# A graph network in one kernel: rings of four in the first edge stage, two window bases fewer in the attention loop, two setup casts on another engine

## The chip, the cores and the metric

One core of one Trainium2 chip. The metric is the time of one execution in device microseconds (us), as the median of several runs. Engines are called by their short names: PE (TensorE), PEld (its weight loads), DVE (VectorE), ACT (ScalarE), POOL (GpSimd), SP (SyncE, which issues most of the plain transfers).

## The reference

The graph has 3,125 nodes and 103,125 edges (50,000 random pairs in both directions, and a loop at every node), sorted by destination. Four layers stand one after another, each wrapped as `x = layernorm(x + layer(x))`:

```
L0: h = x @ W_node; a score per edge from h[src], h[dst] and edge_attr_16;
    softmax over the edges of a node, out[dst] += h[src] * attn, plus h, layer norm
L1: three steps of feat = feat - segment_sum((feat * d)[src], dst) * d, and their weighted sum
L2: for l in range(3):
        m = relu(concat([x[src], edge_attr]) @ msg_W[l] + msg_b[l])
        x_new = l2norm(relu(concat([segment_sum(m, dst) / cnt, x]) @ agg_W[l] + agg_b[l]))
        if l < 2: edge_attr = relu(concat([x_new[src], x_new[dst], edge_attr]) @ edge_W[l] + edge_b[l])
L3: propagation over the same edges, without new weights
```

`edge_attr` of the third layer has 64 columns and is 26 MB in all; what is computed for each edge is a product with a 64x64 matrix, plus a row of a node table at `src`, a relu, and a sum over the edges of a destination.

## The kernel before

**Tiles.** `CH` = 512 edges form a tile (128 partitions, `J` = 4 edges in each), 202 tiles in all. Since the edges are sorted, all destinations of a tile lie in a window of `W` = 20 nodes; the base of each tile's window stands in `base_cur`. Nodes come in `S.NB` = 25 blocks of 128.

**Stages**, one after another, in microseconds from the start of the profiled span: setup and first projection to 117, the attention loop 117 to 1221 (`attention_phase`, 202 tiles), node update and the products of the first propagation 1221 to 1490, the first edge stage (`edge_phase`, tag A) 1490 to 2307, the second edge stage (tag B) 2364 to 3237, the third (tag C) 3304 to 4178, then the last propagation.

**How an edge stage is ordered.** `pipeline` writes the work of each engine as a software pipeline. For every slot s it calls a list of pairs (lag, step), and a step with lag k then works on tile s-k. Rounds of R slots form a hardware loop, with some rounds written out ahead and behind, so the buffers of a ring can be told by `q`, the slot's place in its round. Semaphores count tiles, so an engine's order is fixed and only its waits move.

**The first edge stage** is called with `counts` and `parts`, which gives it R = 5 before:

- POOL, `gather`: four indirect DMAs for each tile, each fetching 128 rows of 64 values of the node table at the indices in `index`. It waits until the tile R-1 earlier has been added (`msg_pre`) and skips tiles for which `by_product(q)` holds.
- **Tiles by product**: the tile with q = R-1 isn't gathered. Its rows come as a product with one-hot matrices. DVE's `compare` writes 25 one-hot blocks `e_hot`, a part of them in every slot (the list `cuts`), PE's `pick` multiplies each of the 25 with the node table split in three bf16 parts (4 products of 192 columns for a block, 100 for a round), and DVE's `collect` sums the parts into `e_rows` of q = R-1. The first picks of the next round overwrite the same PSUM banks and so wait for `collected`. `sources` on PE spreads the next such tile's source numbers.
- PE, slot by slot: `turn` (two transposes of the edge features), `pick`, `scatter` (sum over the window, 4 products), `messages` (2 products), `turn_counts`, and `sources` once in a round.
- DVE: `collect` (once in a round), `add_message` (adds the gathered rows), `add` (adds the window's sums to `acc`), `build` (the one-hot of destinations), `compare`. At the start of each round `WindowBases.load` reads the bases of the round and of `back` tiles ahead of it into registers by one load.
- ACT: `take_index`, `evacuate`, `relu_message`, and with counts `widen_counts` and `keep_counts`. `take_index` of tile t waits for the landing of the rows of tile t-R.
- **Counts**: a 3200 x 3200 matrix of edge counts is transposed on the side. In each of the first 25 rounds ACT widens 25 blocks of 128 x 128 to bf16, PE turns them against the identity, ACT narrows them to bytes and SP stores them; `group(q)` says which of the 25 blocks a slot takes. From round 25 on (`unturned` is false) this work is gone.

**The attention loop** has rings of ten; its DVE steps work on tiles up to eight slots back, and `WindowBases` is made there with `back` = R = 10, so a round's load reads 20 values.

**Setup**: DVE converts the indices and makes `src_h`, a f16 copy of all source numbers less half the node count, and two casts of the identity; ACT issues the loads of the weights. Both are done ahead of the first projection, in which ACT copies `xT` for the first time.

Of the kernel before, what the change touches and what calls it, by code (L numbers as in the profile page):

```python
# [6 lines left out]
ALU = mybir.AluOpType  # L7
ACT = mybir.ActivationFunctionType
AX = mybir.AxisListType
P = 128  # L10
J = 4
# [31 lines left out]
def later(t, ring):  # L43

    return not (isinstance(t, int) and t < ring)
# [90 lines left out]
def phase_semaphores(nc, ctx, tag=""):  # L136

    taken = []

    def sem(name):  # L140
        taken.append(nc.alloc_semaphore(name=name + tag))
        return taken[-1]

    def close():
        nc.clear_and_free_semaphores(taken)
        nc.all_engine_barrier()  # L146
    ctx.callback(close)
    return sem
# [7 lines left out]
def setup_phase(nc, S, G, x, src, dst, copies):  # L156
# [6 lines left out]
    TB = -(-S.T // P)  # L163
    with ExitStack() as ctx:
        sb = lambda name, shape, dt: ctx.enter_context(nc.sbuf_tensor(name, shape, dt))
        sem = phase_semaphores(nc, ctx)
# [7 lines left out]
        src_f, dst_f = G.src_f[:, 0:S.T, :], sb("dst_f", [P, S.T, J], F32)  # L174
# [2 lines left out]
        ps_top, ps_count, ps_base = (ctx.enter_context(nc.psum_tensor(n, [P, 512], F32)) for n in ("ps_top", "ps_count", "ps_base"))  # L177
        idx_clear, idx_in, x_in, x_clear, rows_ready, w_clear, w_in = (
            sem(n) for n in ("idx_clear", "idx_in", "x_in", "x_clear", "rows_ready", "w_clear", "w_in"))
        ident_z, ident_ok, iotas, turned, moved, vch, cols_ok, topped, base_ok, spread = (  # L180
            sem(n) for n in ("ident_z", "ident_ok", "iotas", "turned", "moved", "vch", "cols_ok", "topped", "base_ok", "spread"))
        last = S.TF - (TB - 1) * P
        with nc.Block() as block:
# [46 lines left out]
            def _(dve):  # L230
# [6 lines left out]
                link = Chain(dve, vch)  # L237
# [56 lines left out]
                link(dve.tensor_scalar(tmp[:, :, :], G.src_b[:, :, :], -float(P), None, ALU.mult))  # L294
                link(dve.tensor_tensor(G.src_r[:, :, :], src_f[:, :, :], tmp[:, :, :], ALU.add))
                link(dve.tensor_scalar(G.src_neg[:, :, :], G.src_r[:, :, :], -1.0, None, ALU.mult))
                link(dve.tensor_scalar(G.src_h[:, 0:S.T, :], src_f[:, :, :], -float(S.half), None, ALU.add))
                dve.wait_ge(ident_ok, 1)
                link(dve.tensor_copy(G.ident_bf[:, :], G.ident[:, :]))
                link(dve.tensor_copy(G.ident_h[:, :], G.ident[:, :]))  # L300

            @block.scalar
            def _(act):

                act.wait_ge(w_clear, 1)
                for dst_ap, src_ap in copies:
                    act.dma_start(dst_ap, src_ap).then_inc(w_in, 16)
                act.wait_ge(w_in, 16 * len(copies))

            @block.tensor  # L310
# [220 lines left out]
def attention_phase(nc, S, G, table0, tableA, edge_attr_16):  # L531


    C0 = D + H
    R = 10
    assert S.NB * W <= 512
    with ExitStack() as ctx:
        sb = lambda name, shape, dt: ctx.enter_context(nc.sbuf_tensor(name, shape, dt))
        pb = lambda name, cols=512: ctx.enter_context(nc.psum_tensor(name, [P, cols], F32))
        sem = phase_semaphores(nc, ctx)  # L540
        ring = lambda f: [f(q) for q in range(R)]
        pair = lambda f: [f(q) for q in range(2)] * (R // 2)
        ea = ring(lambda q: sb(f"s_ea{q}", [P, J * 16], F32))
# [22 lines left out]
        v_window, v_block, v_zero = ps_v[:, 0:W], ps_v[0:JW, 32:32 + J].unsqueeze(2), ps_v[0:H, 40:41]  # L566
        v_score = [ps_v[:, c:c + J * H].rearrange("p (j h) -> p j h", h=H) for c in (64, 96)] * (R // 2)
        v_weight = [ps_v[:, c:c + J * H].rearrange("p (j h) -> p j h", h=H) for c in (128, 160)] * (R // 2)
        ea_in, win_in, rows_in = (ring(lambda q: sem(f"s_{n}{q}")) for n in ("ea", "wi", "ri"))
# [6 lines left out]
        with nc.Block() as block:  # L576
            @block.sync
            def _(sp):
                def load(t, q, i):
                    if later(t, R):  # L580
                        sp.wait_ge(turned, 2 * (t - R + 1))
                        sp.wait_ge(winbd_ok, t - R + 1)
                    elif isinstance(t, int) and t == 0:
                        sp.wait_ge(cleared, 1)
                    load_edges(sp, S, ea[q], ea_last, edge_attr_16, t, ea_in[q])
                    sp.dma_start(win[q][:, :], window_copy(tableA, window_base(sp, S, G, t))).then_inc(win_in[q], 16)
# [18 lines left out]
            def _(dve):  # L605

                link = Chain(dve, vch)
# [84 lines left out]
                def add(t, q, i):  # L692
# [1 line left out]
                    dve.wait_ge(added, t) if later(t, 1) else None  # L694
                    dve.wait_ge(summed, t + 1)
                    dve.tensor_tensor(window, window, ps_w[0:C0 + 1, 0:W], ALU.add).then_inc(added, 1)  # L696
                windows = WindowBases(nc, mybir.EngineType.DVE, S, G, R)

# [555 lines left out]
def edge_phase(nc, S, G, tag, table, target_table, w_edge, w_msg, edges, known=None, keep=None, counts=None, reload=None, parts=None, mixed=None):  # L1256
# [13 lines left out]
    with ExitStack() as ctx:  # L1270
        sb = lambda name, shape, dt: ctx.enter_context(nc.sbuf_tensor(name + tag, shape, dt))
        pb = lambda name: ctx.enter_context(nc.psum_tensor(name + tag, [P, 512], F32))
        sem = phase_semaphores(nc, ctx, tag)
        R = 5 if counts else 7 if mixed else 6
        TURNS = R
        stop = S.NB if counts else None
        ring = lambda f: [f(q) for q in range(R)] * (TURNS // R)
# [561 lines left out]
def gnn_program(nc, x, src, dst, edge_attr_16, edge_attr_64, W_node, W_edge, attn_src, attn_dst, ln_gamma, ln_beta,  # L1839
# [13 lines left out]
    with ExitStack() as ctx:  # L1853
# [49 lines left out]
        with ExitStack() as edge_ctx:  # L1903
# [25 lines left out]
            with nc.sbuf_tensor("x0", [P, S.NB, D], F32) as G.x0:  # L1929
                keep_x_phase(nc, S, G)  # L1930
                for l in range(3):
# [35 lines left out]
                    if l == 2:  # L1967
                        with nc.If(passes > 1):
                            nc.all_engine_barrier()
                            with nc.Fori(0, passes):  # L1970
                                edge_phase(nc, S, G, "Z", src_table[2], dst_table[2], [wt["edge0"], wt["edge1"]], wt["msg2"], edge_attr_64)
                        nc.end_ifs()
                        nc.all_engine_barrier()
# [36 lines left out]
```

## Time and profile before

| what | value |
| --- | --- |
| median of three runs | 4426.41 us (4420.65, 4426.49, 4426.41) |
| the profiled execution | 4419.33 us |
| its span | 4417.4 us |
| around the span | 1.9 us |
| mean granted clock of PE | 0.915 |
| busy in the span | PE 85%, PEld 75%, DVE 68%, POOL 62%, ACT 39% |
| indirect DMAs of stage A (L1427) | 648 |

Busy shares are averages over stages with different limits. A stage is read on its own, by the busy time of each engine in it and by the waits that end last in it. "Idle" ahead of an instruction is the time in which its engine did nothing; behind "<-" stands what ended it, and "issue" stands for time in which the engine waited for nothing that the profile shows. `x` is a number of instructions. PEclk is the clock that was granted to PE, as a share of the full one. A row by stretch gives its bounds and length, the busy time (x instructions) of PE, PEld, DVE, ACT and POOL, then PEclk, the busy share of the DMA engines and GB/s. Matmuls overlap, so that the distance from start to start, and not the duration, tells what one costs.

### The profile page before, as it was taken

The page shows a single profiled execution, that of the slowest core. Times are in us where ns is not written, and L with a number is a line of the kernel's source. Part 1 is how long each engine was busy: PE and PEld are TensorE (multiplying, and loading weights), DVE is VectorE, ACT ScalarE, POOL GpSimd, SP SyncE. Part 2 cuts the span into 40 slices and gives each one's busy share as a digit, 9 for nine tenths or more (in the row PEclk, how much of TensorE's full clock was granted, in tenths as well). Part 3 has the DMA queues.
Part 4 walks back from the last instruction along what each step waited for, and adds up shares of the span by engine and source line. Part 5 has one row for each costly group of instructions (what it writes and reads, how often), then busy time and mean ns, then how long its engine had stood idle before and what let it go on. Part 6 is the DMA issues. An engine that isn't in the chain of part 4 may idle for free. (4 is left out here: it accounts for less than half of the span.)

```text
span 4417.4 us, 121266 instructions
## 1 busy us (share of the span) xinstructions
PE 3749.7 (85%) x34827; PEld 3328.0 (75%) x34827; DVE 3018.8 (68%) x10410; ACT 1730.5 (39%) x5847; POOL 2737.4 (62%) x2878
## 2 busy tenths in 40 slices
PE   2788888888859699888887999999979999999877
PEld 1666666666759588887776888888858888888777
DVE  5778888888875667676766666666646666666465
ACT  0555555555521466662223333333333333333220
POOL 0777777777600377777764777777737777777600
PEclk9989999999969799999987999999969999999888
DMA  1222212221100244443324444444433333333200
GB/s 28 36 35 33 32 32 33 33 32 33 27 8 2 62 114 111 113 112 98 93 73 117 133 129 130 129 131 130 129 92 92 88 87 89 87 87 87 68 2 9
DMA packets 388542, 326.14 MB, mean 74 GB/s; under 512 B 183937, under 2 KB 338744, under 8 KB 388298
## 3 DMA queue, kind: packets, MB, share of 16 engines
q0 software_dynamic: 91136, 140.77, 15.2%
q1 hardware_dynamic: 294554, 182.28, 14.3%
q8 instruction: 76, 1.25, 0.1%
q14 instruction: 168, 1.38, 0.1%
q10 hardware_dynamic: 2608, 0.46, 0.1%
HBM read 248.49 MB, written 74.75 MB: 73 GB/s over the span
## 5 line engine op out<-in xcount | busy, mean ns | idle before, releaser
L600 POOL DMA_INDIRECT s_rows<-table,s_index x808 | 784.0, 970 | 304.9 <-issue 218.8
L1101 PE MATMUL ps_p<-parts,adj 128*128 128x192 bf16 (+1 forms) x3750 | 333.2, 249 | 65.5 <-DVE parts L1179 62.7
L1101 PEld LDWEIGHTS ps_p<-parts,adj 128*128 128x128 fp8e4 x3750 | 320.4, 118 | 78.3 <-issue 41.0
L783 PE MATMUL ps_counts<-s_ohkey,s_ohsrc 128*128 128x500 f16 x808 | 224.2, 403 | 106.8 <-issue 106.3
L721 ACT ACTIVATE s_away<-iota_p,src_neg 128x128 f16<-128x128 f16 x808 | 255.4, 386 | 0.0
L629 DVE TENSOR_SCALAR s_ohkey<-iota_key,s_key 128x500 f16<-128x500 f16 x808 | 241.2, 359 | 0.0
L650 DVE TENSOR_TENSOR adj<-adj,ps_counts 128x500 f32 x202 | 134.2, 664 | 117.6 <-issue 115.6
L765 PE MATMUL ps_turned<-iota_key,iota_p 128*128 128x256 f16 x1212 | 181.8, 291 | 37.7 <-PEq L146 37.7
L783 PEld LDWEIGHTS ps_counts<-s_ohkey,s_ohsrc 128*128 128x128 f16 x808 | 74.6, 109 | 163.9 <-issue 124.6
L1427 POOL DMA_INDIRECT e_rows1A<-src_table,e_index1A x164 | 155.8, 950 | 50.0 <-issue 49.1
L1427 POOL DMA_INDIRECT e_rows0A<-src_table,e_index0A x164 | 154.8, 944 | 50.5 <-issue 45.7
L1427 POOL DMA_INDIRECT e_rows2A<-src_table,e_index2A x160 | 151.3, 946 | 48.8 <-issue 45.7
L1427 POOL DMA_INDIRECT e_rows3A<-src_table,e_index3A x160 | 150.9, 943 | 48.8 <-issue 48.2
L765 PEld LDWEIGHTS ps_turned<-iota_key,iota_p 128*128 128x128 f16 x1212 | 126.5, 104 | 56.4 <-issue 37.9
L1427 POOL DMA_INDIRECT e_rows0C<-table_c,e_index0C x116 | 111.2, 959 | 70.9 <-ACT e_index3C L1550 35.9
L1427 POOL DMA_INDIRECT e_rows0B<-src_table,e_index0B x116 | 110.1, 949 | 69.5 <-ACT e_index3B L1550 34.4
L741 ACT ACTIVATE s_mdiag<-stack_id,s_mcol 80x20 f32<-80x20 f32 x202 | 62.5, 309 | 199.2 <-DVE s_mcol L656 198.9
L824 PEld LDWEIGHTS ps_sums<-s_oh,s_msg 128*69 128x69 f32 x1616 | 135.6, 151 | 1.5 <-DVE acc L696 0.6
L656 DVE TENSOR_REDUCE s_mcol<-ps_masked 80x1 f32<-80x512 f32 x202 | 135.9, 673 | 0.8 <-PE ps_masked L801 0.5
L801 PEld LDWEIGHTS ps_masked<-ident,s_masked 128*80 128x80 f32 x808 | 98.8, 126 | 48.8 <-issue 10.6
L824 PE MATMUL ps_sums<-s_oh,s_msg 128*69 128x20 f32 x1616 | 133.5, 219 | 0.5 <-DVE acc L696 0.5
L726 ACT ACTIVATE s_ohsrc<-s_away 128x512 f16<-128x512 f16 x202 | 127.2, 630 | 17.0
(941 smaller groups left out, 13359.2 us busy)
## 6 DMA issues: line engine op xcount, KB each, us to landing
s_rows<-table,s_index POOLq DMA_INDIRECT x808
adj<-turned_counts SPq DMA_DIRECT2D x27, 357.2 KB
s_ea<-in_edge_attr_dram SPq DMA_DIRECT2D x201, 32.0 KB
e_ea0A<-in_edge_attr_dram SPq DMA_DIRECT2D x41, 128.0 KB
features<-e_featT_0A SPq DMA_DIRECT2D x41, 128.0 KB
features<-e_featT_1A SPq DMA_DIRECT2D x41, 128.0 KB
e_ea1A<-in_edge_attr_dram SPq DMA_DIRECT2D x40, 128.0 KB
e_ea2A<-in_edge_attr_dram SPq DMA_DIRECT2D x40, 128.0 KB
```

The costliest lines, as they stand in the source:

```text
L600: pool.indirect_dma_start(rows[q][:, j, :], None, table0, bass.IndirectOffsetOnAxis(ap=index[q][:, j:j + 1], axis=0)).then_inc(rows_in[q], 16)
L629: ins = dve.tensor_scalar(ohkey[q][j][:, :], G.iota_key[:, :], key[:, bass.ds(t, 1), j], None, ALU.is_equal)
L650: dve.tensor_tensor(window, window, ps_a[:, 0:S.NB * W], ALU.add).then_inc(adj_ok, 1)
L656: dve.reduce_max(mcol[q][:, :], ps_m[0:H * W, :], axis=AX.X).then_inc(mcol_ok, 1)
L721: ins = act.activation(away[q][:, j, :], G.iota_p[:, :], ACT.Abs, bias=G.src_neg[:, bass.ds(t, 1), j])
L726: act.activation(ohsrc[q][:, :, :], away[q][:, :, :], ACT.Relu, bias=1.0, scale=-1.0).then_inc(src_ok, 1)
L765: pe.matmul(out, G.iota_p[:, :], G.iota_key[:, 0:columns], start=True, stop=True)
L783: ins = pe.matmul(ps_a[:, 0:S.NB * W], ohsrc[q][:, j, :], ohkey[q][j][:, :], start=(j == 0), stop=(j == J - 1))
L801: ins = pe.transpose(ps_m[0:H * W, j * P:(j + 1) * P], masked[q][:, j, :, :].rearrange("p h w -> p (h w)"), G.ident[:, :])
L824: ins = pe.matmul(ps_w[0:C0 + 1, 0:W], msg[q][:, j, :], oh[q][:, j, :], start=(j == 0), stop=(j == J - 1))
L1101: ins = pe.matmul(ps[n % NPS][:, 0:n_cols], weights[:, b, m * P:(m + 1) * P], parts[(k - 1) % 2][:, b, 0:n_cols], start=(b == 0), stop=(b ...
L1427: pool.indirect_dma_start(rows[q][:, j, :], None, table, bass.IndirectOffsetOnAxis(ap=index[q][:, j:j + 1], axis=0)).then_inc(rows_in[q], 16)
```

## The change

Four things. In the first edge stage R is 4 where it was 5: every fourth tile is made by product (50 in place of 40) and the other 152 are gathered, all rings have four buffers, the 25 one-hot blocks fall 6, 7, 6, 6 on the slots of a round, and the counts 6, 6, 6, 7, in 25 rounds of four tiles where it was 25 rounds of five. In the attention loop `back` is 8 where it was 10, so a round's load reads 18 values. In setup `src_h` and the f16 identity are made by ACT where DVE made them.

```diff
--- before.py
+++ after.py
@@ -177,6 +177,7 @@
         ps_top, ps_count, ps_base = (ctx.enter_context(nc.psum_tensor(n, [P, 512], F32)) for n in ("ps_top", "ps_count", "ps_base"))
         idx_clear, idx_in, x_in, x_clear, rows_ready, w_clear, w_in = (
             sem(n) for n in ("idx_clear", "idx_in", "x_in", "x_clear", "rows_ready", "w_clear", "w_in"))
+        halved = sem("halved")
         ident_z, ident_ok, iotas, turned, moved, vch, cols_ok, topped, base_ok, spread = (
             sem(n) for n in ("ident_z", "ident_ok", "iotas", "turned", "moved", "vch", "cols_ok", "topped", "base_ok", "spread"))
         last = S.TF - (TB - 1) * P
@@ -294,10 +295,8 @@
                 link(dve.tensor_scalar(tmp[:, :, :], G.src_b[:, :, :], -float(P), None, ALU.mult))
                 link(dve.tensor_tensor(G.src_r[:, :, :], src_f[:, :, :], tmp[:, :, :], ALU.add))
                 link(dve.tensor_scalar(G.src_neg[:, :, :], G.src_r[:, :, :], -1.0, None, ALU.mult))
-                link(dve.tensor_scalar(G.src_h[:, 0:S.T, :], src_f[:, :, :], -float(S.half), None, ALU.add))
                 dve.wait_ge(ident_ok, 1)
                 link(dve.tensor_copy(G.ident_bf[:, :], G.ident[:, :]))
-                link(dve.tensor_copy(G.ident_h[:, :], G.ident[:, :]))
 
             @block.scalar
             def _(act):
@@ -305,6 +304,11 @@
                 act.wait_ge(w_clear, 1)
                 for dst_ap, src_ap in copies:
                     act.dma_start(dst_ap, src_ap).then_inc(w_in, 16)
+                act.wait_ge(ident_ok, 1)
+                act.copy(G.ident_h[:, :], G.ident[:, :]).then_inc(halved, 1)
+                act.wait_ge(moved, 2 * TB * J)
+                act.activation(G.src_h[:, 0:S.T, :], src_f[:, :, :], ACT.Copy, bias=-float(S.half)).then_inc(halved, 1)
+                act.wait_ge(halved, 2)
                 act.wait_ge(w_in, 16 * len(copies))
 
             @block.tensor
@@ -694,7 +698,7 @@
                     dve.wait_ge(added, t) if later(t, 1) else None
                     dve.wait_ge(summed, t + 1)
                     dve.tensor_tensor(window, window, ps_w[0:C0 + 1, 0:W], ALU.add).then_inc(added, 1)
-                windows = WindowBases(nc, mybir.EngineType.DVE, S, G, R)
+                windows = WindowBases(nc, mybir.EngineType.DVE, S, G, R, 8)
 
 
 
@@ -1271,7 +1275,7 @@
         sb = lambda name, shape, dt: ctx.enter_context(nc.sbuf_tensor(name + tag, shape, dt))
         pb = lambda name: ctx.enter_context(nc.psum_tensor(name + tag, [P, 512], F32))
         sem = phase_semaphores(nc, ctx, tag)
-        R = 5 if counts else 7 if mixed else 6
+        R = 4 if counts else 7 if mixed else 6
         TURNS = R
         stop = S.NB if counts else None
         ring = lambda f: [f(q) for q in range(R)] * (TURNS // R)
```

What that makes of the order of instructions is shown at three places. PE in the loop of the first edge stage with counts: the end of one slot and the start of the next, before (`ps_w` scatter, `ps_m` messages, `ps_c` counts, `ps_t` turn, `ps_g` picks):

```order
L1681 MATMUL ps_wA<-e_oh1A,e_msg1A 64x20 x4
L1669 MATMUL ps_mA<-weights,e_featT_2A 128x128 x2
L1747 MATMUL ps_cA<-ident_bf,e_wide0A 128x128 x5
L1630 MATMUL ps_tA<-ident,e_ea3A 128x128
L1631 MATMUL ps_tA<-ident,e_ea3A 128x128
L1708 MATMUL ps_g0A<-node_partsA,e_hot15A 128x192 x2
L1708 MATMUL ps_g1A<-node_partsA,e_hot15A 128x192 x2
```

and now, in the slot that turns seven blocks:

```order
L1685 MATMUL ps_wA<-e_oh0A,e_msg0A 64x20 x4
L1673 MATMUL ps_mA<-weights,e_featT_1A 128x128 x2
L1751 MATMUL ps_cA<-ident_bf,e_wide3A 128x128 x7
L1634 MATMUL ps_tA<-ident,e_ea2A 128x128
L1635 MATMUL ps_tA<-ident,e_ea2A 128x128
L1712 MATMUL ps_g0A<-node_partsA,e_hot13A 128x192 x2
L1712 MATMUL ps_g1A<-node_partsA,e_hot13A 128x192 x2
```

The slot has the same steps; it turns seven blocks (six in the other three slots), and its picks take six or seven one-hot blocks where they took five.

POOL in the same loop, the end of a round (x4 is the four indirect DMAs of a tile), before:

```order
L1422 REGISTER_ALU
L1424 REGISTER_ALU
L1427 DMA e_rows2A<-src_table,e_index2A 128x64 x4
L1422 REGISTER_ALU
L1424 REGISTER_ALU
L1427 DMA e_rows3A<-src_table,e_index3A 128x64 x4
L68 REGISTER_ALU
L68 COMPARE_AND_BRANCH
```

and now:

```order
L1426 REGISTER_ALU
L1428 REGISTER_ALU
L1431 DMA e_rows1A<-src_table,e_index1A 128x64 x4
L1426 REGISTER_ALU
L1428 REGISTER_ALU
L1431 DMA e_rows2A<-src_table,e_index2A 128x64 x4
L68 REGISTER_ALU
L68 COMPARE_AND_BRANCH
```

The round ends behind the third gathered tile where it ended behind the fourth; the tile after it is made by product.

ACT at the end of setup and the start of the first projection, before:

```order
L307 DMA weights<-in_L_gnn_edge_W_dram 64x64
L183 UNCONDITIONAL_BRANCH
L415 UNCONDITIONAL_BRANCH
L428 ACT_TABLE_LOAD
L428 COPY xT<-ps_t 64x128 x25
```

and now:

```order
L306 DMA weights<-in_L_gnn_edge_W_dram 64x64
L308 ACT_TABLE_LOAD
L308 CAST ident_h<-ident 128x128
L310 ACTIVATE src_h<-src_f 128x808
L184 UNCONDITIONAL_BRANCH
L419 UNCONDITIONAL_BRANCH
L432 COPY xT<-ps_t 64x128 x25
```

The table load stands ahead of setup's end, with the two casts behind it; the rows L297 and L300 are gone from DVE.

## Rows read from the trace of the kernel before

**Rows 1.** Busy time by stretch, attention loop and stage A
```profile
117.00:1221.00 1104.00, 933.62 (x7231) 741.63 (x7231) 894.29 (x3825) 593.74 (x2207) 778.25 (x804) 0.90 0.20 32
1490.00:2310.00 820.00, 713.21 (x7621) 643.75 (x7622) 564.14 (x1688) 412.36 (x898) 613.12 (x649) 0.96 0.40 103
```

**Rows 2.** Line L1427 (the gathers of stage A): duration min/median/max, first and last start
```profile
L1427 POOL DMA_INDIRECT e_rows0A<-src_table,e_index0A x164: 940/944/996, 1492.5 to 2296.6; - x164
L1427 POOL DMA_INDIRECT e_rows1A<-src_table,e_index1A x164: 940/944/1045, 1497.5 to 2301.6; - x164
```

**Rows 3.** POOL in order of time, a gathered tile's last DMA and the next
```profile
1711.48 0.94 POOL L1427 DMA_INDIRECT e_rows3A<-src_table,e_index3A  x1 [0.30 <-issue]
1712.73 0.94 POOL L1427 DMA_INDIRECT e_rows0A<-src_table,e_index0A  x1 [0.31 <-issue]
```

**Rows 4.** Busy time in 100 us of stage A, with counts and without
```profile
1700.00:1800.00 100.00, 90.59 (x1008) 82.36 (x1007) 70.21 (x210) 68.51 (x130) 75.68 (x80) 0.98 0.43 112
2100.00:2200.00 100.00, 87.41 (x873) 77.99 (x871) 70.22 (x211) 22.50 (x80) 75.62 (x81) 0.93 0.35 91
```

**Rows 5.** PE in order of time, one slot of a round with counts
```profile
1704.58 0.61 PE L1681 MATMUL ps_wA<-e_oh0A,e_msg0A 128*64 128x20 f32 x8
1705.12 0.71 PE L1669 MATMUL ps_mA<-weights,e_featT_1A 128*128 128x128 f32 x4
1705.67 0.44 PE L1747 MATMUL ps_cA<-ident_bf,e_wide4A 128*128 128x128 bf16 x5
1705.95 0.28 PE L1630 MATMUL ps_tA<-ident,e_ea2A 128*128 128x128 f32 x1
1706.17 0.33 PE L1708 MATMUL ps_g0A<-node_partsA,e_hot10A 128*128 128x192 bf16 x2
...
1707.91 0.64 PE L1681 MATMUL ps_wA<-e_oh1A,e_msg1A 128*64 128x20 f32 x8
```

**Rows 6.** PE in order of time, the first picks of a round
```profile
1718.15 0.40 PE L1708 MATMUL ps_g0A<-node_partsA,e_hot0A 128*128 128x192 bf16 x2 [0.91 <-DVE e_rows4A L1474]
...
1721.36 0.79 PE L1681 MATMUL ps_wA<-e_oh4A,e_msg4A 128*64 128x20 f32 x8
```

**Rows 7.** Busy time in the two microseconds within rows 6
```profile
1719.50:1721.50 2.00, 2.00 (x15) 1.63 (x12) 1.17 (x3) 0.68 (x1) 1.39 (x3) 0.50 0.64 163
```

**Rows 8.** Waits 1600 to 1900: total us, times, longest
```profile
DVE e_msg3A L1512 <- DMA e_rows3A<-src_table,e_index3A: 34.4, 15, 2.5
PE ps_g0A L1708 <- DVE e_rows4A L1474: 13.6, 15, 0.9
```

**Rows 9.** DVE in order of time: message, compares, collect
```profile
1714.41 0.43 DVE L1512 TENSOR_TENSOR e_msg3A<-ps_mA,e_rows3A 128x256 f32<-128x256 f32 x1 [2.47 <-DMA e_rows3A<-src_table,e_index3A]
...
1715.05 0.48 DVE L1467 TENSOR_SCALAR e_hot0A<-ps_srcA,node_number 128x512 bf16<-128x512 f16 x1
...
1717.01 0.55 DVE L1474 TENSOR_REDUCE e_rows4A<-ps_g0A 128x128 f32<-128x384 f32 x1
```

**Rows 10.** Waits 2050 to 2250, on ACT
```profile
ACT e_index3A L1550 <- DMA e_rows3A<-src_table,e_index3A: 39.5, 10, 4.1
```

**Rows 11.** DVE in order of time, first instruction of two rounds of attention
```profile
328.39 0.68 DVE L650 TENSOR_TENSOR adj<-adj,ps_counts 128x500 f32 x1 [8.02 <-issue]
...
381.58 0.68 DVE L650 TENSOR_TENSOR adj<-adj,ps_counts 128x500 f32 x1 [5.01 <-issue]
```

**Rows 12.** Line L103 (load of window bases): ns, start; two of attention, two of A
```profile
L103 DVEq TENSOR_LOAD <-base_cur x1: 4496/4496/4496, 323.6 to 323.6; - x1
L103 DVEq TENSOR_LOAD <-base_cur x1: 1350/1350/1350, 379.9 to 379.9; - x1
L103 DVEq TENSOR_LOAD <-base_cur x1: 2609/2609/2609, 1710.5 to 1710.5; - x1
L103 DVEq TENSOR_LOAD <-base_cur x1: 1226/1226/1226, 1750.6 to 1750.6; - x1
```

**Rows 13.** DMA queues 400 to 800 (packets, MB, share), that of the code
```profile
q14 instruction: 36, 0.29, 0.3%
```

**Rows 14.** Setup's end in order of time
```profile
51.92 0.58 DVE L297 TENSOR_SCALAR src_h<-src_f 128x808 f16<-128x808 f32 x1
52.54 0.23 DVE L299 CAST ident_bf<-ident 128x128 bf16<-128x128 f32 x1
52.80 0.23 DVE L300 CAST ident_h<-ident 128x128 f16<-128x128 f32 x1
...
56.15 1.28 ACT L428 ACT_TABLE_LOAD   x1 [56.15 <-PEq L146]
```

## The prediction

> **What bounds the kernel now.** I read the busy time by stretch first, because the change touches three stretches. In stage A (1490 to 2310) PE is busy 713 of 820 us, POOL 613, DVE 564 and ACT 412 [rows 1]. No share is full there, so I asked next whether POOL ever stands still: a gather DMA takes 944 ns [rows 2] and the next one starts 1.25 us after it, with 0.30 us of "issue" between, even where the next tile begins [rows 3]. 648 gathers by 1.248 us are 809 us, from 1492.5 to the last start at 2301.6 [rows 2]. With some 5 us behind the last start, until DVE has added the last window, that is the whole stage of 815 us: **POOL bounds stage A**, at 4.99 us for a gathered tile and 20.0 us for a round of five. The shares by 100 us say how near the others are [rows 4]. Of a round of 20 us with counts PE is busy 18.1, DVE 14.0 and ACT 13.7; without counts PE 17.5, DVE 14.0, ACT 4.5. PE is the next bound by far.
>
> In the attention loop DVE is busy 894 of 1104 us [rows 1]; its rounds of ten tiles begin with an idle time of 8.0 or 5.0 us that ends on "issue", in turn [rows 11]. Nothing releases DVE there but its own load of bases, its branch and its code, so what is saved there is saved from the end.
>
> **Stage A: POOL.** The gathered tiles fall from 162 to 152, a round of four has three of them: 3 x 4.99 = 15.0 us where five tiles took 20.0. POOL alone would make the stage 50 us shorter.
>
> **Stage A: PE.** From one scatter to the next a slot with counts takes 3.33 us [rows 5]. By starts: scatter 0.54, messages 0.55, five count blocks 0.28, turns 0.22, then 20 picks to 1707.91, 1.74 with the last one's tail. In every round, whatever its length, PE does 100 picks and 25 count blocks; only scatter, messages and turns are per tile. I cost a pick at 0.084 us and a count block at 0.066, with 1.32 for the rest of a slot and its gaps (3.33 - 1.68 - 0.33). A round of four with counts is then 8.4 + 1.65 + 4 x 1.32 + 0.22 for spreading the sources, which is an estimate scaled from these rows: **15.6 us**, over POOL's 15.0. A round without counts is 13.9, under it. So PE takes over in the 25 rounds with counts, by 0.6 us, and POOL keeps the 25 rounds behind them. The two tiles over cost 10 us as before.
>
> **What is late next in a round.** Two things. First, collect: the first picks of a round find their one-hots and PSUM ready 0.91 us late, always after DVE's `e_rows4A` [rows 6, 8]. On DVE the chain is message at 1714.41, compares from 1715.05, collect at 1717.01, done at 1718.05 [rows 9], and its start is a wait of 2.47 us for the gathered rows. With PE as the bound these rows lie ready, and the message follows PE's messages instead: by my placing of the same durations collect ends (with six compares of 0.39) 4.75 us after PE's messages begin, and PE reaches the picks 5.1 us after. So no gap in the count rounds, by a margin of only 0.3 us. In the others PE gets there after 4.3 us and waits 0.5 us, which the round of 15.0 has room for.
>
> Second, the clock. In the round of 1718 the 20 picks took from 1718.15 to 1721.36, 3.2 us where 1.68 is usual [rows 6], at a granted clock of 0.50, 1.2 GHz, right after PE had been idle for 0.91 us [rows 7]. I counted 6 such rounds of 25 with counts and 9 of the 15 without; the means of the clock are 0.98 and 0.93 there [rows 4]. Now they are paid for by POOL's slack. After the change 24 picks at the low clock cost 24 x 0.076 = 1.8 us, all on the path in a count round, and in a later one 13.9 + 0.5 + 1.8 = 16.2, so 1.2 us over POOL's 15.0. The low clock came behind an idle gap, and it was rarer in the rounds with less idle time; gaps go from the count rounds and halve in the others. So I take 2 of 25 count rounds and 6 of 25 later ones: 3.6 + 7.2 = 11 us.
>
> **Sum for stage A**: 25 x 15.6 + 25 x 15.0 + 10 + 6 (start and tail, as now) = 781, plus 11 for the clock = 792. Against 815 that is **23 us less**. From below: POOL alone, 50 less. From above: see the rivals.
>
> **DVE, ACT, SP, queues.** DVE does the same 25 compares and one collect per round and a fifth less of the rest: at most 14.0 of 15.0 us, and its load of bases shrinks (below). ACT widens and narrows the same 25 blocks: at most 13.7 of 15. Both are covered by PE's or POOL's round; without that cover each is 1.3 us or less from being the bound. `take_index` waits for the rows of the tile R earlier, 39.5 us in ten rounds [rows 10]. With R = 4 that tile is the one that DVE is just about to add, so evacuations and relus behind it in ACT's queue can follow a landing. Lower end 0, since in count rounds the rows lie ready; upper end 0.5 us per later round, 12 us, where POOL leads and rows land last. I take 0 and keep 12 for the range. SP's loads and stores are the same number per tile; POOL has no new instruction, and passes one gathered tile fewer per round.
>
> **Attention.** The load of 20 bases takes 4.50 us in one round and 1.35 in the next; ten bases in stage A take 2.61, and 1.23 in one round of four [rows 12]. The first value's address is 40 bytes times the round in attention and 20 in stage A, so the short ones fall exactly where it is a multiple of 16 bytes. The long kind costs (4.50 - 2.61) / 10 = 0.19 us a value, the short kind 0.01. Two values less save 0.38 us in one half of 18 rounds and nothing in the other: 3.4 us. But `back` = 8 also shifts the addresses: the second round's load starts at value 2, which makes it long (1.35 to 4.1, 2.7 lost), and the last one's at value 192, which makes it short (1.4 gained). If single values behind the last full 16 bytes are dear too (two of 18, 0.2 each), the nine short rounds lose up to 3.6 more. Together between +2.1 and -1.5; I take **1 us**, nearer to the upper end since the ten bases of stage A, two of them behind full 16 bytes, are short with 1.23 [rows 12]. The bounds are -3 and +4. In stage A each load begins at a multiple of 16 bytes, and should take under 1 us in every round, where it took 2.5 in three of four.
>
> The Trainium skill ("Runtime: NRT & Kernel Launch", section on instruction fetch mechanics) gives about 200 ns for each register that such a load fills, even in bulk; by that the sum would be 2 x 0.2 x 18 = 7.2 us. By that rule the trace agrees in every second round only (4.50 for 20), and contradicts it in the others (1.35 for 20).
>
> **Setup.** DVE loses `src_h` and `ident_h`, 0.62 + 0.26 us from start to start, at the very end of setup [rows 14]: 0.9 us. ACT does them while DVE still converts. The table load of 1.28 us moves ahead, but `xT` would wait for PE's transposes until nearly the same moment, so I give it 0.1. **1.0 us**, bounds 0 and 2.2.
>
> **Total**: 23 + 1 + 1 = 25 us. From the profiled execution's 4419.3 this gives 4394. That execution lies 7.1 us below the median of the runs shown, and one of the three runs lies 5.8 below it too, so I put the median at **4397**, between the sum and the sum plus 7.
>
> **Rivals.**
>
> *POOL bounds every round.* If PE's slots pack tighter than I count (its products overlap, so 15.6 may be 15.0), stage A loses 50 us: 4419 - 50 - 2 = 4367. Against it: PE is busy 18.1 of 20 us already. Chance 0.08.
>
> *The clock is no better than now.* With the old rates, 6 and 15 of 25 rounds, it costs 6 x 1.8 + 15 x 1.2 = 29 us in place of 11, and the time is 4415. For it: the pattern of one idle gap per round stays. Chance 0.14.
>
> *Slower: the low clock in most rounds.* The mechanism is the gap ahead of the first picks. If collect comes later than I place it (margin 0.3 us), PE idles once in every count round, and each time the next 24 picks run at half the clock. Price: 0.9 + 1.8 us on 25 count rounds and 1.2 on 25 later ones, 98 us; 781 + 98 gives 879, 64 over now, so 4419 + 64 - 2 = 4481. It is slower than now once 36 of these 98 us are paid, so from some 37% of the rounds. For it: 15 of 40 rounds are hit now (one in [rows 6, 7]). Against: dense rounds were hit less. With part of the rounds 4425 to 4450 is likelier than the whole price. Chance 0.10.
>
> *The attention loop stops reloading its code.* A boundary's idle time exceeds the load by 8.02 - 4.50 = 3.5 and 5.01 - 1.35 = 3.7 us [rows 11, 12], and the queue that carries code moved 36 packets in 400 us, about five in each of 7.4 rounds [rows 13]. If the loop, being one load register pair shorter, were to fit, 18 x 3.5 = 63 us would go: about 4334. The order of instructions shows hardly any difference in length, so I give it 0.04. The Trainium skill (same page and section) has it that a taken branch to code outside the current window must fetch it before execution goes on; by that rule the trace agrees with the 3.5 us, and a loop a few values shorter would still pay them.
>
> *The change isn't what it says*: the order shows three gathered tiles per round and counts of 6 and 7, so this gets nothing.
>
> **How the numbers follow.** Forecast (4380 to 4412) 0.64, POOL 0.08, clock as now 0.14, slower 0.10, no reload 0.04. The range of 8 in 10 leaves out the reload and the worst of the slower case: 4368 to 4430. 0.2% is 9 us, about what a measurement here can tell from no change: faster means under 4417. The forecast, POOL and the reload are faster (0.76), and a third of "clock as now" (0.04): 0.80. Same: the rest of it, 0.10. Slower: 0.10.
>
> **What would show it.** Stage A from first gather to last add: 792 us. Gathers still 1.25 us apart in later rounds, starts of rounds 15.0 to 15.3 us apart; in count rounds 15.6 to 15.9, with POOL waiting for `msg_pre` or an index some 0.6 us a round and PE's gaps gone. The wait of PE for the collected tile gone in count rounds, about 0.5 us later. Load of bases in stage A under 1 us, in attention 4.1 and 1.4 in turn. Wrong if count rounds take 17 us (PE's wait for DVE or the granted clock of 0.50 in most of them), if DVE or ACT shows no idle time there, or if the attention loop moves by more than 5 us.

## The result and the profile after

The changed kernel takes 4312.22 us in the median (4311.34 to 4313.4), against 4423.53 for the kernel before on the same chip: ratio 0.9752, 95% interval 0.9735 to 0.9769. That is 111 us less; the forecast of 4397 stood 27 us below the kernel before, and the result is far outside the range. The profiled execution has 4311.39 us and a span of 4309.7, 107.7 less than the span before, and the table divides these 107.7.

Where it went, by the first and last instructions of each stage in the two traces:

| part (us) | before | after | difference |
| --- | --- | --- | --- |
| start of the span to the first `adj` of attention | 120.7 | 119.1 | -1.6 |
| attention, first to last `adj` | 1091.4 | 1018.0 | **-73.4** |
| from there to the first gather of stage A | 280.4 | 280.4 | 0 |
| stage A, first gather to last `acc` | 814.2 | 778.5 | **-35.7** |
| all that follows (its 3 us stay unexplained) | 2110.7 | 2113.7 | +3.0 |

Two thirds lie in the attention loop, for which I had put 1 us. DVE in order of time at two round boundaries of attention (they answer to [rows 11]):

```profile
568.97 0.68 DVE L654 TENSOR_TENSOR adj<-adj,ps_counts 128x500 f32 x1 [3.89 <-issue]
...
618.19 0.68 DVE L654 TENSOR_TENSOR adj<-adj,ps_counts 128x500 f32 x1 [1.40 <-issue]
```

The idle times of 8.0 and 5.0 us became 3.9 and 1.4. Summed over the loop the line's idle time on "issue" fell from 115.6 to 50.4 us. The load of bases (line L103, answering to [rows 12]) took this in rounds 2 and 3, and in 19 rounds of stage A:

```profile
L103 DVEq TENSOR_LOAD <-base_cur x1: 1583/1583/1583, 208.8 to 208.8; - x1
L103 DVEq TENSOR_LOAD <-base_cur x1: 4069/4069/4069, 260.0 to 260.0; - x1
L103 DVEq TENSOR_LOAD <-base_cur x19: 594/597/602, 1511.6 to 1792.8; - x19
```

The boundary now costs what the load costs, and nothing on top: the 3.5 us beside it are gone. The DMA queue that carries code shows that these transfers are gone too. From 300 to 1100 us, before and then after ([rows 13] is the same queue over 400 us):

```profile
q14 instruction: 74, 0.61, 0.3%
```

```profile
q14 instruction: 1, 0.01, 0.0%
```

Stage A did as forecast, a little better. The first picks of two rounds with counts and of two later ones, PE in order of time:

```profile
1628.04 0.33 PE L1712 MATMUL ps_g0A<-node_partsA,e_hot0A 128*128 128x192 bf16 x2
...
1643.66 0.33 PE L1712 MATMUL ps_g0A<-node_partsA,e_hot0A 128*128 128x192 bf16 x2
...
1963.98 0.34 PE L1712 MATMUL ps_g0A<-node_partsA,e_hot0A 128*128 128x192 bf16 x2 [0.22 <-DVE e_rows3A L1478]
...
1978.96 0.34 PE L1712 MATMUL ps_g0A<-node_partsA,e_hot0A 128*128 128x192 bf16 x2 [0.18 <-DVE e_rows3A L1478]
```

A round with counts takes 15.62 us, from the second on each one the same, with no idle time ahead of the first picks; a later one takes 14.75 at first and then 14.98 (12 gathers by 1.25), with 0.2 us of idle time where it was 0.9 [rows 6]. By stretches of 100 us, with counts and without ([rows 4]):

```profile
1530.00:1630.00 100.00, 100.00 (x1190) 94.66 (x1186) 86.55 (x253) 78.79 (x137) 72.68 (x78) 1.00 0.44 118
1930.00:2030.00 100.00, 97.46 (x1076) 89.52 (x1074) 90.38 (x264) 24.34 (x87) 75.62 (x81) 1.00 0.36 97
```

PE is busy all the time, POOL 72.7 of 100 us and waiting, then POOL is back at 75.6, which is its full pace. The granted clock is 1.00 in both. The waits of POOL for DVE, 1520 to 1790:

```profile
POOL e_rows0A L1431 <- DVE e_msg0A L1516: 13.2, 14, 1.0
```

### The profile page after: what moved, and what is told of

Its sections match the earlier page's. It is cut to its first block and busy times, and to the rows that moved or that the text cites. A ratio compares the mean times of both kernels' runs of the same rounds, so it can differ in the third digit from the quotient of the medians.

```text
span 4309.7 us, 123610 instructions
## 1 busy us (share of the span) xinstructions
PE 3776.4 (88%) x35867; PEld 3379.7 (78%) x35867; DVE 3126.9 (73%) x10678; ACT 1716.9 (40%) x5809; POOL 2689.0 (62%) x2838
## 5 line engine op out<-in xcount | busy, mean ns | idle before, releaser
L604 POOL DMA_INDIRECT s_rows<-table,s_index x808 | 772.1, 956 | 246.9 <-issue 217.3
L1431 POOL DMA_INDIRECT e_rows0A<-src_table,e_index0A x204 | 192.6, 944 | 74.4 <-issue 58.1
L1431 POOL DMA_INDIRECT e_rows1A<-src_table,e_index1A x204 | 192.5, 943 | 64.7 <-issue 63.8
L1431 POOL DMA_INDIRECT e_rows2A<-src_table,e_index2A x200 | 188.7, 944 | 61.0 <-issue 59.8
L654 DVE TENSOR_TENSOR adj<-adj,ps_counts 128x500 f32 x202 | 134.1, 664 | 52.6 <-issue 50.4
L1431 POOL DMA_INDIRECT e_rows0C<-table_c,e_index0C x116 | 111.3, 959 | 70.8 <-ACT e_index3C L1554 35.7
L1431 POOL DMA_INDIRECT e_rows3B<-src_table,e_index3B x116 | 112.2, 967 | 35.4 <-issue 34.7
```

Of the source, the lines that this page charges most:

```text
L604: pool.indirect_dma_start(rows[q][:, j, :], None, table0, bass.IndirectOffsetOnAxis(ap=index[q][:, j:j + 1], axis=0)).then_inc(rows_in[q], 16)
L654: dve.tensor_tensor(window, window, ps_a[:, 0:S.NB * W], ALU.add).then_inc(adj_ok, 1)
L1431: pool.indirect_dma_start(rows[q][:, j, :], None, table, bass.IndirectOffsetOnAxis(ap=index[q][:, j:j + 1], axis=0)).then_inc(rows_in[q], 16)
```

## The experiments

Three questions were open: what in the change freed the attention loop of its code transfers, whether the value of a base load lies in its number or its address, and what bounds either stage now. The runs were made on several chips, on which the kernel before takes 4417.14 to 4427.24 us, so "less" and "more" below are distances to the kernel before on the same chip; the changed kernel lies 111.3 us under it.

**e1_back8**: only the attention part.

```diff
-                windows = WindowBases(nc, mybir.EngineType.DVE, S, G, R)
+                windows = WindowBases(nc, mybir.EngineType.DVE, S, G, R, 8)
```

> The kernel before with the attention load of 18 bases in place of 20, nothing else. Theory A (the attention loop of DVE is one instruction shorter and no longer fetches code in each round): 65 to 75 us less than before, idle time at the round boundaries 1.4 and 3.9 us in turn. Theory B (the gain needs the earlier start of the loop too, which the setup casts gave): no change beyond 3 us, boundaries 5 and 8 us. Theory C (it is the smaller number of values alone): 0.4 us in every second round, 4 us less at most.

4346.93 us against 4419.41 (ratio 0.9836, 0.9819 to 0.9852), so 72 us less from this one number. The loop took 1012.4 us, boundaries 1.3 and 3.9 us. The loop alone is 79 us shorter; what lies behind the last gather of stage C took 248 us where it was 239, for a reason that no run here separates. Theory C falls at once. B falls too as it was put: the setup casts aren't needed.

**e2_back9**: 19 bases.

```diff
+                windows = WindowBases(nc, mybir.EngineType.DVE, S, G, R, 9)
```

> The kernel before with 19 bases. The load then begins at a multiple of 16 bytes in no round. Address theory: every load takes 4.1 to 4.3 us, where it was 4.50 and 1.35 in turn, so the loop is about 9 x 2.8 - 9 x 0.3 = 23 us longer. The loop has as many instructions as before: by theory A code is fetched in each round still, boundary idle 7.7 us in all rounds. Number theory (a value costs a fixed time): 0.2 us less a round, 4 us shorter.

4444.37 us in one run, 25 *more* than before. Fewer values, and slower: the boundaries take 7.7 to 8.1 us in every round, the code queue carries 71 packets, and the load is long every time:

```profile
L103 DVEq TENSOR_LOAD <-base_cur x1: 4274/4274/4274, 491.2 to 491.2; - x1
L103 DVEq TENSOR_LOAD <-base_cur x1: 4266/4266/4266, 547.7 to 547.7; - x1
```

So the address decides, as [rows 12] had suggested, and the number theory is out: a load is short where its first value stands a multiple of 16 bytes behind the start of `base_cur`, which with 19 values happens in no round.

**e3_setup**: only the two casts moved to ACT, with 20 bases and R = 5 left as they were (the diff is the first three hunks of the change).

> The kernel before with only the two casts moved to ACT. The chain through setup is 0.9 us shorter. Theory A: nothing else, within 3 us of before. Theory B, placement: DVE has two instructions fewer ahead of the attention loop, whose end so lies two instructions earlier in the code; if that decides, the boundaries fall by 3.5 us each and the time by 60 to 65 us.

4360.04 us in one run, 59 less. The boundaries fell to 4.3 and 1.1 us, which is the long and the short load of 20 bases without the 3.5 us, and the loop to 1018.9. Theory B, in a wider form, holds: moving two instructions out of DVE's code ahead of the loop is enough alone, and so is one instruction less within it (e1). The 1 us of setup itself is there beside it: the first `adj` came at 118.6 where it was 120.7. As in e1 the time fell by less than the loop, 59 against 72 us, and 250 us lie behind the last gather of stage C.

**e4_r4**: only R = 4.

```diff
-        R = 5 if counts else 7 if mixed else 6
+        R = 4 if counts else 7 if mixed else 6
```

> The kernel before with only R = 4 in the first edge stage. Stage A from first gather to last add 778 us in place of 814, so 36 us less, the attention loop as before. If the stage after it (DVE loads, code placement) also moves, more or less than 36.

4385.89 us (ratio 0.9924, 0.9908 to 0.9941), 34 less; stage A took 780.7 us, attention 1089.6 with 73 code packets. The ring change has nothing to do with the attention loop.

**e5_len_plus**: e1 with one semaphore instruction a round more, one of them in the rounds written out ahead of the loop and one in it.

```diff
                 def add(t, q, i):
                     window = G.acc[0:C0 + 1, bass.ds(windows.base(), W)]
+                    if q == 5:
+                        dve.sem_inc(padding, 1)
...
```

> The kernel of run e1_back8 with one semaphore instruction on DVE for each round of the attention loop (two more ahead of the loop's last instruction, one in the rounds ahead of it and one in the loop). Placement theory (code is fetched in every round once the loop's last instruction lies nine or more behind the start of a block of 128 instructions, where e1 has eight): it now lies ten behind, so the boundaries are 4.9 and 7.4 us again, some 73 code packets between 300 and 1100 us, and the time is 55 to 65 us over e1_back8's, about 4405. Rival (the smaller number of values freed it): stays at 4347.

4423.39 us in one run, 3.9 less than before, where e1 had 72.5 less: all but 4 us of the gain is gone. 74 packets, boundaries of 5.0 and 7.6 us. The time is 18 us over the 4405 expected; 8 of these are the chip's, the others stay open.

**e6_shift**: the changed kernel with three semaphore instructions ahead of the loop.

```diff
+                for _ in range(3):
+                    dve.sem_inc(padding, 1)
                 windows = WindowBases(nc, mybir.EngineType.DVE, S, G, R, 8)
```

> The changed kernel with three semaphore instructions on DVE ahead of the attention loop, none in it. The loop is as long as in the changed kernel (343) and ends nine instructions behind a start of 128 in place of six. Placement theory: code is fetched in each round again, 4312 + 60 = 4372. Length theory (343 fits, 344 doesn't): stays at 4312.

4384.03 us in one run, 43 less than before where the changed kernel has 111 less: 68 us for three instructions that run once (60 were expected). 74 packets again. A loop of the same length that begins three instructions later fetches its code in every round, so the length theory is out; e3, whose loop is one instruction longer, fetches none. Nor is it the place where the loop begins: before and e1 begin at the same instruction and differ.

Put together, with the place of the loop's last instruction in DVE's code as counted in the built programs:

| run | last instruction | code packets, 300 to 1100 | boundaries in all, us | loop, us |
| --- | --- | --- | --- | --- |
| after | 966 | 1 | 50.4 | 1018.0 |
| e3_setup | 967 | 1 | 50.7 | 1018.9 |
| e1_back8 | 968 | 1 | 49.9 | 1012.4 |
| before | 969 | 74 | 115.6 | 1091.4 |
| e4_r4 | 969 | 73 | 115.3 | 1089.6 |
| e2_back9 | 969 | 71 | 141.7 | 1116.2 |
| e6_shift | 969 | 74 | 115.3 | 1088.3 |
| e5_len_plus | 970 | 74 | 112.5 | 1088.7 |

Up to 968 there is no code transfer in a round, from 969 on about five a round. The kernel before lay one instruction beyond the edge. That the expectations above count nine and eight "behind a start of 128" is my placing of the blocks, from when packets arrived in the first trace; the runs show the edge between 968 and 969, not where a block begins or how many instructions it holds. A packet carries 0.61 MB / 74 = 8.2 KB. That the edge hangs on the last instruction's place is what fits all eight runs; why it lies there is open.

**e7_spread**: the counts over fifty rounds.

```diff
-            group = lambda q: (S.NB * q // R, S.NB * (q + 1) // R)
-            unturned = lambda t: not (S.late or isinstance(t, int) and t >= S.NB * R)
+            HALF = (S.NB + 1) // 2
+            second = lambda t: S.late or isinstance(t, int) and t >= S.NB * R
+            group = lambda t, q: ((HALF + (S.NB - HALF) * q // R, HALF + (S.NB - HALF) * (q + 1) // R) if second(t)
+                                  else (HALF * q // R, HALF * (q + 1) // R))
+            row = lambda t, i: i - S.NB if second(t) else i
+            unturned = lambda t: not (isinstance(t, int) and t >= 2 * S.NB * R)
...
```

> The changed kernel with the counts turned in fifty rounds in place of twenty-five: thirteen blocks of a row in rounds 0 to 24, the other twelve in rounds 25 to 49. Theory (PE bounds the count rounds by 0.6 us, POOL the others): PE's round is 15.62 - 0.8 = 14.8 us everywhere, POOL's is 14.98, so stage A takes 25 x 0.64 = 16 us less than 778.5, about 763, and the time 4296. Rival (something in the rounds is bound by ACT or DVE): stage A moves by less than 5 us. Were PE's low clock to return, rounds of over 16 us would be seen.

4307.73 us (ratio to before 0.9732, 0.9716 to 0.9749), stage A 770.6: 8 us less than after the change, half of what was expected. It is the fastest kernel of the study, though its interval overlaps that of the changed kernel. Rounds take 15.08 us with 13 blocks and 15.03 with 12:

```profile
1530.00:1630.00 100.00, 100.00 (x1148) 93.22 (x1146) 89.12 (x260) 55.29 (x139) 75.89 (x80) 1.00 0.44 111
1930.00:2030.00 100.00, 100.00 (x1146) 93.60 (x1146) 88.64 (x260) 53.60 (x142) 75.69 (x80) 1.00 0.43 110
```

That PE bounds the count rounds of the changed kernel is shown: taking half of their blocks away took 0.54 us from them. But I had priced a block at 0.066 us. By starts six of them take 0.33 in the changed kernel, 0.055 each:

```profile
1549.38 0.50 PE L1751 MATMUL ps_cA<-ident_bf,e_wide1A 128*128 128x128 bf16 x6
1549.71 0.28 PE L1634 MATMUL ps_tA<-ident,e_ea0A 128*128 128x128 f32 x1
```

So PE's round with 13 blocks would be 15.62 - 12 x 0.055 = 15.0, an estimate from these rows, and POOL is no faster. In e7 no gather has more than the usual 0.30 us of idle time ahead of it, as here from 1530 to 1630:

```profile
POOL e_rows1A L1435 <- issue: 6.7, 22, 0.3
...
POOL e_rows0A L1435 <- DVE e_msg1A L1520: 1.8, 6, 0.3
```

From 1450 to 1790 the gathers of e7 begin 1.256 us apart in the mean, so that twelve take 15.07; a few of them take up to 1.03 us, for which the mean is 0.951 where the changed kernel has 0.943. With the counts spread POOL stands at its full pace in every round, and PE within 0.1 us of it. So a count round gave 0.54 us and not 0.64, and the later rounds, which take 14.93 in the mean in the changed kernel, gave 2 to 3 us back.

**e8_aligned**: the changed kernel with each round's 18 bases held in a copy from a multiple of 80 bytes on.

```diff
+            if self.spaced is not None:
+                cells = self.spaced[0:1, bass.ds(20 * i, count)]
...
+                pool.tensor_copy(held[:, :, 0:R], each(G.base_cur[0:1, 2:192])).then_inc(spaced_ok, 1)
+                pool.tensor_copy(held[:, :, R:R + 8], each(G.base_cur[0:1, 12:202])[:, :, 0:8]).then_inc(spaced_ok, 1)
+                pool.tensor_copy(spaced[0:1, 400:410], G.base_cur[0:1, 192:202]).then_inc(spaced_ok, 1)
```

> The changed kernel with the attention loop's bases read from a copy that holds each round's 18 values from a multiple of 80 bytes on (POOL writes the copy ahead of the loop). Address theory: all loads take 1.6 us in place of 4.07 and 1.58 in turn, so nine rounds and one ahead of the loop give 2.5 us each, 22 to 25 us less, 4288. Number theory: no change. The loop's last instruction lies eight behind a start of 128, as in e1_back8, so no code is fetched in the rounds.

The address theory held and the forecast of the time failed badly: 4405.72 us, 21.5 less than before, so 90 of the changed kernel's 111 us are lost. The boundaries are 1.5 us in every round, no code is fetched, and yet the loop takes 1083.8 us. DVE now waits for rows, "DVE s_rows L651 <- DMA", 62.1 us in 75 waits from 400 to 1000. Gathers take 0.958 us where they took 0.944, through all stages, and in attention one in four or five takes 1.1 to 1.5, most of them over 1.4. The chip isn't the reason: e7 ran on the same one with 0.944.

**e9_aligned_act**: the same, the copies written by ACT.

```diff
-                pool.tensor_copy(held[:, :, 0:R], each(G.base_cur[0:1, 2:192])).then_inc(spaced_ok, 1)
+                act.copy(held[:, :, 0:R], each(G.base_cur[0:1, 2:192])).then_inc(spaced_ok, 1)
...
```

> As e8_aligned, with the copy of the bases written by ACT in place of POOL. Theory (the three POOL copies made every later gather longer, 958 ns in place of 944 and some 1.5 us, while the loads themselves did become short): gathers 944 ns again, load 1.6 us and boundary 1.5 us in all rounds, attention loop 22 to 25 us under the changed kernel's 1018, time 4288. Rival (evenly short boundaries leave DVE waiting for rows, so POOL is the bound of the attention loop): gathers 944 ns and DVE waits for the landing of rows, time 4305 to 4312.

4346.7 us (ratio 0.984, 0.9824 to 0.9857), so neither forecast, 4288 or 4305 to 4312, was met. The gathers are back at 0.944 us and the later stages with them, so the three small POOL copies had cost 14 ns on each later gather; why is open. The load is short in every round, and DVE waits for the landing of rows, as the rival had it. But the loop takes 1048.0 us, 30 more than after the change, which neither theory held. POOL and DVE in order of time:

```profile
466.35 1.36 POOL L610 DMA_INDIRECT s_rows<-table,s_index  x1 [0.30 <-issue]
```

```profile
466.24 0.23 DVE L633 TENSOR_TENSOR s_oh<-rel,ps_vector 128x80 f32<-128x80 f32 x1
466.39 0.16 DVE L636 TENSOR_TENSOR s_winbd<-s_win,ps_vector 80x16 f32<-80x16 f32 x1
466.47 1.12 DVE L639 TENSOR_SCALAR s_ohkey<-iota_key,s_key 128x500 f16<-128x500 f16 x4
```

The slow gather began 0.12 us ahead of DVE's four f16 compares, and ended at 467.71, 0.12 us after they did (466.47 + 1.12). That is the pattern: 71 of the 73 gathers over 1.1 us between 400 and 1000 end 0.12 us after a fourth compare, whatever their start. Sorting the gathers from 400 to 1000 by the nearest such start: of 66 that began 0.1 to 0.3 us ahead of it 64 took over 1.1 us, of 87 that began at another distance up to 1.3 us 7 did. In the changed kernel only 5 began in that place, and 4 of them were slow. Where DVE has slack it waits for the landing of each tile, and I take it that it so locks into one phase with POOL, here a bad one.

**e10_both**: e9 and e7 together.

> e9_aligned_act and e7_spread together. If the gains add: 4288 - 5 to 8 = 4281 to 4283. It would be the fastest of all.

4338.25 us, where 4281 to 4283 was forecast: the loss of e9 remains (a loop of 1053.3 us), and stage A keeps e7's gain (770.3). It is 8.5 us further below the kernel before than e9, as e7 was 8.2 further than the changed kernel; the aligned loads bring a loss.

**e11_phase**: e9 with DVE's one-hots earlier in the slot.

```diff
-                pipeline(dve, S.T, [(2, add_counts), (7, exponent), (6, mask_maxima), (2, attend), (4, merge), (5, take_maxima),
-                                    (3, reduce), (7, weigh), (0, build), (8, add)], R, windows)
+                pipeline(dve, S.T, [(2, add_counts), (7, exponent), (6, mask_maxima), (2, attend), (0, build), (4, merge), (5, take_maxima),
+                                    (3, reduce), (7, weigh), (8, add)], R, windows)
```

> As e9_aligned_act, with DVE's one-hots of a slot (build) moved from behind weigh to behind attend, some 2 us earlier in its slot. Phase theory (POOL bounds the attention loop at 808 x 1.25 = 1010 us, and a gather takes 1.4 us where DVE's four f16 compares start 0.1 to 0.3 us behind it, which in e9 is so in one tile of two since DVE waits for the landing): the phase between the two engines is another, so the share of slow gathers changes clearly from e9's 77 of 486; with few of them the loop takes 1015 to 1025 us, 4308 in all. Rival (the slow gathers come from something else in the copy of the bases): 77 of 486 slow again, 4345.

4319.74 us (ratio 0.9778, 0.9762 to 0.9795), 27 less than e9, the loop 1029.1. Between 400 and 1000 the gathers over 1.1 us fell from 73 of 456 to 39 of 469. Of these 39, 26 began up to 0.16 us ahead of the compares and 13 up to 0.14 us after their start, and all 39 ended 0.12 us after the fourth compare. So the compares hold the gather back, and the phase theory holds in its direction; but the bad phase is wider than I had put it, and the time stayed 12 us over its forecast because half of the slow gathers did.

**What bounds the attention loop now** is POOL. 808 gathers by 1.25 us are 1010 of its 1018 us. Line L604 in the changed kernel from 400 to 1000:

```profile
L604 POOL DMA_INDIRECT s_rows<-table,s_index x478: 940/944/1492, 399.9 to 998.9; - x160
...
  issue: 127.4, 418
  DVE s_msg L692: 15.2, 50
```

478 gathers in 600 us are 1.255 us each, POOL's full pace; 0.30 us of "issue" or of a wait that ends with it lies ahead of each. Before it was 438, with waits of 59.6 us for DVE. This is why e8, e9 and e11 could take 25 us off DVE's loads of bases (56.9 to 32.0 us in all) and gain nothing.

## Why the prediction was wrong

- **The code transfers.** The step that failed is the rival "the attention loop stops reloading its code", given 0.04 because "the order of instructions shows hardly any difference in length". Mechanism and price were right (18 x 3.5 = 63 us; the boundaries lost 65 and the loop 73), the chance was not. The question was not how much shorter the loop is but where it ends: between 968 and 969 lies an edge, the loop ended at 969 (e1, e3, e5, e6), and each of two parts of the change moved its end back across. With the rival set aside the sum had 1 us for attention, so 72 of the 85 us between forecast and result lie here; that the attention loop moves by more than 5 us was among the prediction's own signs of being wrong. I had 3.5 us a round on the table that no load explained, and a queue with five packets a round, and did not ask how far the loop was from fitting. The Trainium skill's rule ("Runtime: NRT & Kernel Launch", instruction fetch mechanics), that a taken branch to code outside the window must fetch it first, is one with which the trace agrees: with 71 to 74 packets the boundaries hold 3.5 us beside the load, with one packet none. That a loop shorter by little would still pay was my conclusion, and it was wrong.
- **Base loads.** The address theory was right: long loads 4.07, short ones 1.58, 0.6 in stage A, and 4.27 in each round of e2. The short ones did cost 0.2 us more for their two single values, which I had weighed down. My 1 us was of the right size. The Trainium skill's 200 ns a register (same page and section), which the page gives for loads from HBM where these read SBUF, fits the long loads (4.27 for 19 is 225 ns) and not the short ones (1.35 for 20 is 68 ns).
- **Setup**: 1.0 us forecast, `tab` was first written at 57.55 in place of 58.50, so 0.95.
- **Stage A**: 792 us forecast, 778.5 measured, 36 us less in place of 23. The estimate for a count round, 15.6 us, was met by 15.62, and POOL's 15.0 by 14.98. The 15.6 was luck in part: a count block takes 0.055 us (0.28 for five in [rows 5]) and not 0.066, so 25 of them cost 1.4 and not 1.65, and the rest of the round 14.2 and not 13.9. The term mis-sized is the clock: I had taken 11 us for eight rounds at 1.2 GHz, and from the second round on none was seen; the granted clock is 1.00 in the shown stretches. That is 11 of the 13.5 us. The gap that went ahead of the low clock went to 0 and to 0.2 us. My worry about collect coming late, 0.3 us of margin, did not come true in count rounds.
- **The landing coupling** of `take_index` on ACT cost nothing that PE shows, as taken: ACT waits 74.5 us for `e_rows2A` in 300 us of later rounds, and PE is busy 97% there.

## What to carry to other kernels

A hardware loop whose rounds open with idle time that nothing releases, while a queue carries code each round, may be one instruction from fitting: count where it ends, and try a few instructions less in it or ahead of it before anything is tuned inside. Compare the load of registers by the address it starts from, not by its number of values. And before shortening an engine, ask how far the next is from its own pace: after 70 us DVE's attention loop met POOL's 1.25 us a gather, and every further saving on DVE was lost or worse.

## What the hardware showed that was not expected

- The place of a loop's end in DVE's code was worth 68 us in 4400, with three instructions ahead of the loop (e6), and the edge lies between two neighbouring instructions (968 and 969).
- A register load of 20 values took 1.35 us from a multiple of 16 bytes and 4.50 from 8 bytes beside it; 19 values off it took 4.27, 8 on it 0.60.
- POOL's gathers took 0.944 us, but 1.3 to 1.5 where DVE's f16 compares started 0.1 to 0.3 us behind them (64 of 66 in e9), and ended 0.12 us after the compares did. The Trainium skill ("GPSIMD Engine Reference", specifications) says that POOL shares its SBUF interfaces with DVE, with contention from some DVE instructions; by that the trace agrees in that it happens beside these compares. Not every gather beside them is hit: in e11, 24 of the 28 that began in their first 0.18 us took 1.05 to 1.21 us, while 12 ended ahead of the compares, ten of these after 0.94 or 0.95 us; there the four compares took 1.27 to 1.33 us, where beside a slow gather they take 1.12.
- Three small copies on POOL ahead of the loop made the later gathers of the program 14 ns longer in the median (0.958 in e8, 0.944 in e9).
